# Moving the four loads of second-choice results from SyncE's DMA queue to ScalarE's

### What does this kernel compute?

```python
gates = softmax(xt @ Wg.T)
scores, inds = top_k(gates, 2)
scores = scores / sum(scores)
h = silu(g) * u                      # per expert, hidden 128
y = sum(y_all[inds] * scores)        # first and second choice
shared = silu(xt @ Ws_gate.T) * (xt @ Ws_up.T) @ Ws_down.T
y = y + sigmoid(xt @ Wsg.T) * shared
out = x + y
```

### Which lines change?

Before, SyncE issued the eight loads, first and second choice in turns. After, SyncE issues the four loads of first choices, and ScalarE issues the four of second choices. ScalarE's instructions stand in its stream behind the SiLU of shared step `n0 + 2` and the cast of step `n0 + 1` (`n0 = NG_FIRST * SJ = 20`), with the same wait for all result scatters. The bytes, the destinations and the semaphores are the same.

```diff
+        def load_results(queue, c, buf, q):
+            group = slice(q * G4, (q + 1) * G4)
+            queue.dma_start(buf[:, group, :], results_dram[c * T * P:(c + 1) * T * P, :].rearrange(
+                "(p t) d -> p t d", p=P)[:, group, :]).then_inc(results_in[q][c], 16)
...
             for slot in range(YS_RING):
                 sp.wait_ge(ys_sent[slot], 16 * len(range(slot, ET, YS_RING)))
-            for q in range(T // G4):
-                for c, buf in enumerate((first, second)):
-                    sp.dma_start(buf[:, q * G4:(q + 1) * G4, :],
-                                 results_dram[c * T * P:(c + 1) * T * P, :].rearrange("(p t) d -> p t d", p=P)[
-                                     :, q * G4:(q + 1) * G4, :]).then_inc(results_in[q][c], 16)
+            for q in range(TG):
+                load_results(sp, 0, first, q)
...
             for n in range(NG_FIRST * SJ + 1, NG * SJ):
                 shared_next(n)
+                if n == NG_FIRST * SJ + 2:
+                    for slot in range(YS_RING):
+                        act.wait_ge(ys_sent[slot], 16 * len(range(slot, ET, YS_RING)))
+                    for q in range(TG):
+                        load_results(act, 1, second, q)
             hs_high(NG * SJ - 1)
```

### What did one profiled run look like?

The page is one execution under the profiler, slowest core; times in us unless marked ns, Lnnn a source line. Parts: engine busy times, 40 slices in busy tenths (PEclk is TensorE's granted clock), DMA queues, the critical chain, the costliest instruction groups (busy, mean ns, idle before and its releaser), DMA issues.

```text
span 284.4 us, 5661 instructions
## 1 busy us (share of the span) xinstructions
PE 258.9 (91%) x1661; PEld 232.1 (82%) x1661; DVE 164.7 (58%) x516; ACT 136.1 (48%) x353; POOL 128.8 (45%) x158
## 2 busy tenths in 40 slices
PE   0889998998999997899999989999999999999935
PEld 0868787897799885688999987888888888899935
DVE  0567566997687679635697633343343333336981
ACT  0265355774666634544332224666665666643400
POOL 9412136763234222567767720655656656540000
PEclk9999999999999997999999999999999999999977
DMA  6999900000000001998246644666555542228922
GB/s 201 395 383 334 106 1 0 3 1 2 0 0 2 1 0 10 370 353 336 102 116 205 191 136 126 184 183 204 182 166 171 153 137 85 76 74 307 387 120 74
DMA packets 28254, 41.81 MB, mean 147 GB/s; under 512 B 7009, under 2 KB 21090, under 8 KB 27970
## 3 DMA queue, kind: packets, MB, share of 16 engines
q1 hardware_dynamic: 22176, 24.23, 28.6%
q0 software_dynamic: 3792, 10.43, 9.9%
q10 hardware_dynamic: 2258, 6.82, 6.9%
HBM read 24.82 MB, written 18.77 MB: 153 GB/s over the span
## 4 chain that ended last, share of the span: by engine, by line
PE 75%; DVE 13%; ACT 4%; issue 3%; DMA 2%; POOL 2%; SPq 0%; DVEq 0%; ACTq 0%
PE quad L772 14%; PE quad L713 12%; PE result L583 9%; PE result L727 8%; PE result L784 7%; PE quad L560 5%; PE turned L766 4%; DMA attn_w<-in_wk 2%; DVE probs L1108 2%; PE turned L713 2%; PE turned L574 2%; PE quad L778 2%; PE quad L506 1%; PE result L531 1%; PE turned L531 1%
## 5 line engine op out<-in xcount | busy, mean ns | idle before, releaser
L494 POOL DMA_INDIRECT results<-expert_bufs,keep x47 | 45.1, 959 | 43.0 <-ACT expert_bufs L1006 43.0
L772 PE MATMUL quad<-we_sb,expert_bufs 128*128 x188 | 48.5, 380 | 0.3 <-ACT expert_bufs L993 0.3
L420 POOL TENSOR_TENSOR probs<-probs,srec 128x616 f32<-128x616 f32 x16 | 19.5, 1217 | 62.2 <-DVE srec L1122 62.2
L583 PE MATMUL result<-vo_sb,pt_sb 128*128 128x256 f32 (+1 forms) x160 | 39.7, 397 | 3.5 <-DVE x_all L1151 1.7
L1395 DVE TENSOR_TENSOR expert_bufs<-expert_bufs,quad 128x128 f32<-128x128 f32 x47 | 13.5, 287 | 48.2 <-ACT expert_bufs L999 48.2
L453 POOL DMA_INDIRECT tokens_by_expert<-rows,pos x32 | 33.2, 1038 | 11.1 <-issue 7.7
L583 PEld LDWEIGHTS result<-vo_sb,pt_sb 128*128 128x128 f32 (+1 forms) x160 | 30.5, 197 | 9.4 <-issue 2.3
L772 PEld LDWEIGHTS quad<-we_sb,expert_bufs 128*128 128x128 f32 x188 | 32.0, 190 | 3.0 <-issue 0.6
L713 PE MATMUL quad<-x2t_high,wsi_high 128*128 128x256 f32 x112 | 32.1, 287 | 0.0
L713 PE MATMUL quad<-x2t_high,wsi_low 128*128 128x256 f32 x112 | 31.7, 283 | 0.0
L713 PE MATMUL quad<-low,wsi_high 128*128 128x256 f32 x112 | 31.4, 280 | 0.0
(11 more groups left out here) (190 smaller groups left out, 587.6 us busy)
## 6 DMA issues: line engine op xcount, KB each, us to landing
we_sb<-in_w_expert ACTq DMA_DIRECT2D x4, 1536.0 KB, 8.8
expert_bufs<-tokens_by_expert SPq DMA_DIRECT2D x47, 130.0 KB, 2.2
tokens_by_expert<-filler SPq DMA_DIRECT2D x1, 3968.0 KB, 25.4
tokens_by_expert<-tokens_by_expert SPq DMA_DIRECT2D x16, 130.0 KB
rows<-results SPq DMA_DIRECT2D x4, 512.0 KB, 7.5
we_sb<-results SPq DMA_DIRECT2D x4, 512.0 KB, 8.1
x_all<-in_x SPq DMA_DIRECT2D x3, 512.0 KB, 10.5
out_x<-x_all SPq DMA_DIRECT2D x3, 512.0 KB, 6.0
```

Source lines behind the costliest of these rows:

```text
L420: pool.tensor_tensor(p3, p3, srec[:, par, :].unsqueeze(2).to_broadcast([P, H, M]), ALU.mult).then_inc(S["probs_set"], 1)
L494: pool.indirect_dma_start(results_dram, bass.IndirectOffsetOnAxis(keep[:, t, 0:1].bitcast(U32), 0), ys[:, t % YS_RING, :], None).then_inc( ...
L583: last = mm(result_x, pt_sb[0:KEYS[c], c, :], vo_sb[0:KEYS[c], t // TB, c, :], start=(c == 0), stop=(c == KC - 1))
L772: last = mm(quad[:, 0, t % 2, 0:2 * P], xst[:, t % 2, k, :], we_flat[:, bass.ds(off + k * 2 * P, 2 * P)], start=(k == 0), stop=(k == KD - 1))
```

### What were the times without the change?

| what | value |
|---|---|
| median of 3 executions | 285.93 us (285.46 to 286.85) |
| profiled execution: time, span | 286.5 us, 284.4 us |
| TensorE busy, VectorE busy, ScalarE busy | 258.9, 164.7, 136.1 us |
| 258 to 264 us: VectorE busy, DMA rate | 4.76 us, 392 GB/s |
| 264 to 270 us: VectorE busy, DMA rate | 5.63 us, 388 GB/s |
| 270 to 276 us: VectorE busy, TensorE busy | 5.62 us, 1.96 us |
| 276 to 284.4 us: TensorE busy, granted clock | 5.11 us, 0.70 |

### Did it help?

Slower: a run takes 0.89% more time than it did.

The kernel took 288.94 us (median of 9, 287.31 to 289.25) against 285.93 us before (median of 9). The ratio of the two is 1.0089, with a 95% interval of 1.0065 to 1.0112: 2.5 us slower by the ratio, 3.0 us by the medians. The profiled execution took 289.25 us, its span is 287.5 us.

What follows compares the result with a forecast made beforehand. VectorE was taken to bound the kernel, the end moving with its first add of results. The first load's delay, taken as plus 2.0 us, with ScalarE's delay hidden behind it, gave 287.9 us, range 286.3 to 290.6.

Steps and rivals of the forecast that it cites:

- slower as the likeliest: Whole kernel: slower by over 0.5% had chance 0.63, within 0.5% had 0.30, faster by over 0.5% had 0.07.
- VectorE bounds the kernel here, and the end moves as much as the first add.: From the first add of results at 259.76 us, VectorE is busy almost without a gap; its shift moves the end equally.
- The first-choice load may get a third of the rate, as its pieces are smaller.: First load of group 0: with a third of the rate it lands after 1.5 MB, plus 2.6 us.
- strict turns by packet: Worst case at the first load: it lands only after 2.5 MB, and the kernel takes about 291 us.
- Later loads come in time for their adds.: Loads behind the first result load: none is waited for by its add, so they add no loss.
- The first load is 2.0 us late.: First-choice load of group 0: taken as plus 2.0 us, with plus 1.3 at equal bytes and plus 2.6 at a third.
- ScalarE's hold is about 2 us and hidden behind the DMA; VectorE is ready near 260.2.: Four issues of some 0.5 us delay ScalarE, but VectorE reaches the first add before its load has landed.
- Within 0.5% if only a small delay shows.: Case of faster ramp-up with two queues: only ScalarE's delay of 0.4 us shows, 286.3 us; within 0.5% had chance 0.30.

### Why was the prediction right, and where its reasons were not?

**What the time was.** The forecast was 287.9 us, in a range of 286.3 to 290.6, with slower as the likeliest. Measured were 288.94 us. The direction and about the size hold; the forecast took one cause too few and placed the loss at the wrong add.

**The cause of the loss.** A load of 512 KB, the first choices of the second group of tiles (group 1, the first being group 0), landed at 267.3 us instead of 262.4. It shared the DMA engines with loads on ScalarE's queue whose pieces are four times as large. VectorE, which sets the end from there on, wanted it at 266.3 and waited 1.03 us. All the rest of VectorE's work came 2.5 us later, and the last add 2.9 in the trace. With first choices written in pieces of 4 KB, like the second choices, that load landed at about 263.2 us, the wait was gone, and the loss fell from 0.89% to 0.40% (about 0.5 us of that gain are, by an estimate from VectorE's adds, a shorter hold and an earlier first load). With four issues spread over four steps, so that ScalarE was hardly held, the loss stayed at 0.87%, and with ScalarE held 1.0 us longer at 0.85%. So in the change the late load decides, and the hold of ScalarE (its time with the issues) hides before it.

**"VectorE bounds the kernel here, and the end moves as much as the first add."** The first half holds: from the add of group 1 at 267.35 us on, VectorE was again busy almost without a gap, and each later add stands 2.8 us behind its place before (278.54 against 275.75). The second half doesn't: the first add moved by 1.4 us and the add of group 1 by 2.5, after taking off the 0.28 us by which the traces differ.

**"The first-choice load may get a third of the rate, as its pieces are smaller."** The reason was right, the share was not. First choices are written in pieces of 1 KB (rows of 260 words in the tile), second choices in pieces of 4 KB. With the queues exchanged, the 1 KB loads were still the late ones (11.6 us against 6.6 for the loads of group 1), and with 4 KB on both sides the two took 7.5 and 7.8. While both queues had work, from 261 to 265 us, they moved 344 and 342 packets, so the 1 KB queue got a fifth of the bytes (0.34 of 1.61 MB). These are the strict turns by packet that the prediction named as its worst case, with about 291 us. They cost less than that because they didn't hold for the first load: by 261 us SyncE's queue had moved 0.70 MB and ScalarE's 0.61. The Trainium skill, "DMA: Bandwidth & Descriptors", section "Queues, rings and completion order", states that each DMA engine takes turns between its queues and drains a whole packet of descriptors before it switches. By that rule a queue with smaller descriptors gets less. The trace agrees, with equal numbers of the profile's packets; the sizes of 1 and 4 KB are from the trace, not from the page.

**"Later loads come in time for their adds."** This is the step that failed. The sum of the forecast stopped at the first load. Its own share wouldn't have shown the wait. At one part in three of 392 GB/s two loads of 512 KB need 8 us. Counted from 257.5 us (before, 0.98 MB had moved by 260 us, which is 2.5 us at 392 GB/s) the second lands near 265.5 us, an estimate. The kernel before started that add at 264.57, and 2.0 us later, as forecast, it is wanted at 266.6. The load landed at 267.3 and was wanted at 266.3. What was missing is the smaller share, a fifth while both queues had work. SyncE's queue had moved the bytes of two loads (1.05 MB) by 265.1 us, and the second one landed 2.2 us after that; no run shows what held up the rest of it. That the 2.0 us forecast for the first add lie near the 2.5 us by which the second one moved is chance: the first add moved by only 1.4. Sharing harmed the second load of the slow queue most: compared with before, the four first-choice loads landed 1.5, 4.9, 3.9 and 2.3 us later (0.28 us of each is the difference between the traces). The last two were still in time for their adds, as forecast.

**"The first load is 2.0 us late."** It was sized too large: the first load landed 5.4 us after its issue instead of 4.2, plus 1.2 us. By then SyncE's queue had got about half of the bytes, not a third.

**"ScalarE's hold is about 2 us and hidden behind the DMA; VectorE is ready near 260.2."** The hold was sized too small. With both queues issuing at once, four issues took 2.74 us, and VectorE was ready at 261.43, when the first load had just landed (261.1). ScalarE held as long by copies that nobody reads, with all loads on one queue, cost 0.72%, which is 2.1 us, so the hold isn't free. In this change it is hidden, but behind the second load and not the first.

**TensorE's clock was left out.** The last 24 output matmuls took 5.12 us before and 5.47 after. The granted clock, by stretches of the kernel before and then of the kernel after (us, busy times, then PEclk before the DMA share):

```profile
274.00:281.00 7.00, 4.62 (x22) 4.65 (x23) 2.97 (x5) 0.00 (x0) 0.00 (x0) 0.51 0.17 62
281.00:284.00 3.00, 0.49 (x4) 0.28 (x3) 0.48 (x1) 0.00 (x0) 0.00 (x0) 1.00 0.15 51
```

```profile
274.00:278.00 4.00, 0.00 (x0) 0.00 (x0) 3.76 (x6) 0.40 (x1) 0.00 (x0) 1.00 0.33 131
278.00:279.00 1.00, 0.00 (x0) 0.00 (x0) 0.96 (x3) 0.00 (x0) 0.00 (x0) 0.55 0.00 0
...
284.00:285.00 1.00, 0.63 (x3) 0.33 (x2) 0.33 (x1) 0.00 (x0) 0.00 (x0) 0.54 0.00 0
```

In both, TensorE stood idle for some microseconds waiting for VectorE, the clock fell to its lower level (0.50, 1.2 GHz), and the block ran mostly at it. Before, the clock was back at 2.4 GHz for the last matmuls; after, nearly the whole block ran at 1.2 GHz. That is the 0.35 us by which the end moved more than VectorE's adds did. With the hold alone the block took 5.47 us too, and where GpSimd issued the second-choice loads 4.47 us. What decides when the clock comes back was not tested.

**"Within 0.5% if only a small delay shows."** Two queues gave no faster start: from 255 to 260 us 0.98 MB had moved before and 0.93 MB after, and from 258 to 264 us the rate was 392 GB/s in both kernels. There was nothing to win, since one queue already filled the engines. The Trainium skill, "DMA: Bandwidth & Descriptors", section "Issuing engines are not separate DMA queues", says the same: DMAs issued from several engines run on the same 16 DMA engines and interleave, and issuing from a second engine saves only the time of issuing. The trace agrees, with 392 GB/s in both.

### What carries over to other kernels?

Where transfers in one queue already fill the DMA engines and are consumed in turns, one queue delivers them in the order of use; here a second queue made no bytes faster and broke that order. If two queues must share, give their transfers pieces of the same size, since here the queues took turns by packet, and 1 KB pieces got a quarter of the bytes of 4 KB ones while both had work. Follow the shares to the later loads, not only to the first. Two delays in front of one chain can be a maximum and not a sum: here removing most of the hold of the issuing engine, or lengthening it by 1 us, changed nothing, though alone it cost 2.1 us.

### What did the runs show of the hardware?

- Four issues of 512 KB took 2.74 us on ScalarE and the same 2.74 us on SyncE, when both issued at once and one of the two sets had 1 KB pieces; the last of each took 1.2 us, the others 0.38 to 0.53. With 4 KB pieces on both it was 2.15 and 2.00 us. With the queues exchanged, SyncE's issues of 4 KB pieces took 2.22 us and ScalarE's of 1 KB pieces 2.67. What sets these times was not tested by itself.
- GpSimd issued 0.5 us later than SyncE, but its queue had moved only 0.03 MB by 260 us, when SyncE's had moved 0.92 MB. That changed the order of landing for the first two groups: SyncE's first-choice load of group 0 landed 4.2 us after its issue, as in the kernel with one queue, and the wait moved to a second-choice load (6.5 us).
- Two queues with work moved equal numbers of packets from 261 to 265 us: 342 and 344 in the change, 343 and 343 with GpSimd's queue in place of ScalarE's, 351 and 339 with the queues exchanged, 220 and 226 with all packets of 4 KB. The bytes went by the size of the packets.
